# GpSimd instead of ScalarE copies the first two graphs' W1; the weights' spread and b2 products stand behind those graphs' products

### What does this kernel compute?

```python
x = x + gnn(layernorm(x), adj, ...)                 # first part
# second part, xl = layernorm(x), (B, S, D) = (64, 128, 128), E = 8, F = 256
logits = mean(xl, axis=1) @ Wr + br
rw = softmax(logits)
scale = where(rw.sum(0) * S > capacity, capacity / (rw.sum(0) * S), 1.0)
rw = softmax(rw * scale)
top_w, top_i = top_k(rw, 2);  top_w = softmax(top_w)
h = gelu(xl @ W1[e] + b1[e])
y = h @ W2[e] + b2[e]
out = sum over the two experts of top_w * y
x = x + layernorm(out + xl) * gamma + beta
```

### Which lines change?

VectorE makes a third, small table (`first_at`) straight from the indices of the first two graphs, each address on its graph's partition. GpSimd reads two addresses from partition 0, copies two blocks of W1, and does the same from partition 1. ScalarE makes no copies any more. On TensorE the second spread (the weights) and the transpose stand behind the hidden products of the first two graphs, with the b2 products after them, and the addresses of W2 are loaded behind those.

```diff
@@ -164,6 +164,8 @@
         w1_at = sb("w1_at", [1, GRAPHS * TOP], I32)
         w2_at = sb("w2_at", [1, GRAPHS * TOP], I32)
         iota_e = sb("iota_e", [GRAPHS, E])
+
+        first_at = sb("first_at", [FIRST, TOP], I32)
         denseT = sb("denseT", [E, GRAPHS])
         bias2 = sb("bias2", [GRAPHS, D])
 
@@ -206,7 +208,7 @@
         bias2_ready, bias2_out = sem("bias2_ready"), sem("bias2_out")
         bias2_in = [sem(f"bias2_in{n}") for n in range(2)]
 
-        first_picked = sem("first_picked")
+        first_ready, first_picked = sem("first_ready"), sem("first_picked")
         w1_moved = [sem(f"w1_moved{j}") for j in range(PICKS)]
         h_in_psum, gelu_done, e_in_psum = sem("h_in_psum"), sem("gelu_done"), sem("e_in_psum")
         res_ready, first_res_in_psum, first_res_ready = (
@@ -232,6 +234,12 @@
         def graph(tensor, b):
 
             return tensor[:, bass.ds(b * D, D)]
+
+        def first_places(engine, b):
+            _, values = nc.values_load_multi_w_load_instructions(
+                first_at[b:b + 1, 0:TOP], engines=[engine], min_val=0, max_val=(E - 1) * W1C,
+                skip_runtime_bounds_check_because="top-2 of E experts")
+            return values
 
         def places(engine, table, first, graphs, stride):
 
@@ -443,6 +451,16 @@
                 nc.gpsimd.tensor_tensor(rstd[:, par, cut], z_var[:, par, cut],
                                         neg_half[:, cut], ALU.pow).then_inc(z_rstd_ready, 1)
 
+
+            pool.wait_ge(w1_in, 16)
+            pool.wait_ge(cols_ready, 2)
+            pool.wait_ge(first_ready, 1)
+            for b in range(FIRST):
+                at = first_places(mybir.EngineType.Pool, b)
+                for k in range(TOP):
+                    op = nc.gpsimd.tensor_copy(w1_pick[:, b, k, :], w1_sb[:, bass.ds(at[k], W1C)])
+                op.then_inc(first_picked, 1)
+
             pool.wait_ge(late_w_in, 16 * 5)
             pool.wait_ge(experts_ready, 3)
             for n in range(2):
@@ -565,17 +583,6 @@
                                  scale=r1[:, 5:6]).then_inc(route_act, 1)
 
             nc.scalar.preload_act_table(ACT.Gelu)
-
-            act.wait_ge(experts_ready, 1)
-            act.wait_ge(w1_in, 16)
-            act.wait_ge(cols_ready, 2)
-            at = places(mybir.EngineType.Activation, w1_at, 0, FIRST, W1C)
-            for b in range(FIRST):
-                for k in range(TOP):
-                    op = nc.scalar.activation(w1_pick[:, b, k, :],
-                                              w1_sb[:, bass.ds(at[b * TOP + k], W1C)], ACT.Copy)
-                op.then_inc(first_picked, 1)
-
 
             def gelu(g, j):
                 b = g * G + j
@@ -772,6 +779,8 @@
             then(vec.tensor_tensor(rt[:, 4, :], rt[:, 2, :], rt[:, 7, :], ALU.mult))
             then(vec.max(rt[:, 9, :], rt[:, 4, :]))
             then(vec.max_index(top_at[:, :], rt[:, 9, :], rt[:, 4, :]))
+            vec.tensor_scalar(first_at[:, :], top_at[0:FIRST, 0:TOP], float(W1C), None,
+                              ALU.mult).then_inc(first_ready, 1)
             then(vec.tensor_scalar(columns(3), rt[:, 9, 0:1], -1.0, None, ALU.mult), False)
             then(vec.tensor_copy(picked[:, TOP:2 * TOP], top_at[:, 0:TOP]))
             dve.wait_ge(const_ready, 3)
@@ -1030,11 +1039,14 @@
 
             spread(b_w, TOP, 12)
             keep_busy(b_v, WARM[3])
-            spread(b_t, 0, 18)
-            pe.wait_ge(route_dve, 21)
-            nc.tensor.transpose(b_s[0:E, 0:GRAPHS], rt[:, 12, :],
-                                ident[0:GRAPHS, 0:GRAPHS]).then_inc(route_pe, 1)
-            keep_busy(b_v, WARM[4])
+            def later_tables():
+
+                spread(b_t, 0, 18)
+                pe.wait_ge(route_dve, 21)
+                nc.tensor.transpose(b_s[0:E, 0:GRAPHS], rt[:, 12, :],
+                                    ident[0:GRAPHS, 0:GRAPHS]).then_inc(route_pe, 1)
+                keep_busy(b_v, WARM[4])
+
             def first_bias2():
 
                 pe.wait_ge(route_dve, 22)
@@ -1047,8 +1059,6 @@
                                           start=True, stop=True)
                 op.then_inc(first_res_in_psum, 1)
 
-            pe.wait_ge(w2_in, 16)
-            pe.wait_ge(experts_ready, 2)
             pe.wait_ge(xlT_ready, GROUPS)
 
             def hidden(g, j):
@@ -1084,14 +1094,19 @@
 
             def group_step(g, lagging):
                 first = 0 if lagging else LAG
-                at = places(mybir.EngineType.PE, w2_at, g * G + first - LAG, G - first, FC * D)
+                if lagging:
+                    at = places(mybir.EngineType.PE, w2_at, g * G - LAG, G, FC * D)
                 for j in range(G):
                     if not lagging and j == G - 1:
                         pe.wait_ge(experts_ready, 3)
                         pe.wait_ge(bias2_ready, 1)
                     hidden(g, j)
-                    if g == j == 0:
+                    if not lagging and j == FIRST - 1:
+                        later_tables()
                         first_bias2()
+                        pe.wait_ge(w2_in, 16)
+                        pe.wait_ge(experts_ready, 2)
+                        at = places(mybir.EngineType.PE, w2_at, 0, G - first, FC * D)
                     if j >= first:
                         n = TOP * (j - first)
                         if isinstance(g, int) and g == 1 and j == 0:
```

### Where does the old version spend its time?

How to read it: one execution, slowest core, us unless ns; L and a number is a source line. 1 busy time by engine, 2 the same in 40 slices (tenths; PEclk the granted TensorE clock), 3 DMA queues, 4 the chain that set the end, 5 groups by cost and what they waited for, 6 DMA issues and landing times.

```text
span 261.1 us, 6700 instructions
## 1 busy us (share of the span) xinstructions
PE 245.5 (94%) x1774; PEld 213.7 (82%) x1774; DVE 205.1 (79%) x883; ACT 175.5 (67%) x556; POOL 172.8 (66%) x312
## 2 busy tenths in 40 slices
PE   8799999999999999979699999999999999999980
PEld 6467777777777777758469999999999999999980
DVE  3355878988888877786731699999999999999995
ACT  1368989989999999982353666666666666666640
POOL 6886499899999999648010555566655566655553
PEclk9999999999999999999856999999999999999997
DMA  6733323443332222482125676766767776877412
GB/s 199 188 107 77 111 80 98 147 126 118 123 121 82 84 80 84 158 243 76 49 82 176 207 227 210 230 224 193 216 204 235 239 233 204 237 229 222 115 36 80
DMA packets 50331, 40.15 MB, mean 154 GB/s; under 512 B 3691, under 2 KB 45766, under 8 KB 50294
## 3 DMA queue, kind: packets, MB, share of 16 engines
q1 hardware_dynamic: 48000, 35.77, 43.5%
q10 hardware_dynamic: 2198, 3.75, 5.3%
q0 software_dynamic: 96, 0.20, 0.2%
HBM read 14.90 MB, written 4.23 MB: 73 GB/s over the span
## 4 chain that ended last, share of the span: by engine, by line
PE 77%; DVE 7%; POOL 6%; issue 3%; ACT 3%; DMA 1%; POOLq 0%; SPq 0%; DVEq 0%; ACTq 0%
PE bank_q L1066 6%; PE bank_k L1066 6%; PE bank_p L1066 6%; PE bank_v L1077 6%; PE bank_w L1077 5%; PE bank_y L1066 5%; PE bank_t L1077 5%; PE bank_s L1077 5%; PE bank_q L984 4%; PE bank_v L984 4%; PE bank_k L984 4%; PE bank_w L942 4%; PE bank_s L942 4%; PE bank_y L942 4%; PE bank_p L934 4%
## 5 line engine op out<-in xcount | busy, mean ns | idle before, releaser
L862 DVE SCALAR_TENSOR_TENSOR x_res<-xl_res,rstd,x_res 128x128 f32<-128x128 f32 x64 | 35.8, 594 | 1.0 <-POOL rstd L443 0.8
L440 POOL TENSOR_SCALAR z_var<-mv 128x2 f32<-128x2 f32 (+1 forms) x33 | 6.5, 196 | 43.0 <-DVE mv L847 43.0
L395 POOL TENSOR_TENSOR rstd<-ln_var,neg_half 128x8 f32<-128x8 f32 (+1 forms) x21 | 28.3, 1349 | 0.0
L378 POOL TENSOR_SCALAR xn<-x_res,neg_mean,rstd 128x128 f32<-128x128 f32 x64 | 27.7, 448 | 0.5
L432 POOL TENSOR_TENSOR x_res<-x_res,beta_bc 128x512 f32<-128x512 f32 x16 | 21.6, 1350 | 9.3 <-DVE w_bc L807 9.3
L378 POOL TENSOR_SCALAR xl<-x_res,neg_mean,rstd 128x128 f32<-128x128 f32 x60 | 26.0, 447 | 1.6
L587 ACT ACTIVATE hT<-bank_k,w_pick 128x128 f32<-128x128 f32 x64 | 18.3, 368 | 13.2 <-PE bank_k L1066 13.2
L428 POOL TENSOR_TENSOR xl_res<-xl_res,b2bc 128x512 f32<-128x512 f32 x15 | 20.3, 1357 | 9.1 <-DMA b2bc<-bias_scratch 9.1
L587 ACT ACTIVATE hT<-bank_q,w_pick 128x128 f32<-128x128 f32 x64 | 18.2, 368 | 11.9 <-PE bank_q L1066 11.9
L587 ACT ACTIVATE hT<-bank_y,w_pick 128x128 f32<-128x128 f32 x64 | 18.3, 368 | 10.7 <-PE bank_y L1066 10.7
L587 ACT ACTIVATE hT<-bank_p,w_pick 128x128 f32<-128x128 f32 x64 | 18.3, 368 | 10.2 <-PE bank_p L1066 10.2
(11 more groups left out here) (131 smaller groups left out, 677.6 us busy)
## 6 DMA issues: line engine op xcount, KB each, us to landing
w_pick<-w_sb SPq DMA_DIRECT2D x124, 129.0 KB, 2.7
x_res<-in_x SPq DMA_DIRECT2D x16, 256.0 KB, 3.6
adj_sb<-in_adj SPq DMA_DIRECT2D x16, 256.0 KB, 3.2
xl_res<-xl SPq DMA_DIRECT2D x16, 256.0 KB, 2.3
out<-x_res SPq DMA_DIRECT2D x15, 256.0 KB, 3.1
b2bc<-bias_scratch ACTq DMA_DIRECT2D x14, 256.0 KB, 3.6
w_sb<-in_L_ffn_W SPq DMA_DIRECT2D x1, 1024.0 KB, 5.7
b2bc<-bias_scratch SPq DMA_DIRECT2D x1, 256.0 KB, 3.5
```

The lines of the kernel that those rows point to most:

```text
L378: op = nc.gpsimd.tensor_scalar(dst[:, j * D:(j + 1) * D], graph(x_res, g * G + j), neg_mean[:, par, at:at + 1], rstd[:, par, at:at + 1], A ...
L395: nc.gpsimd.tensor_tensor(rstd[:, par, lo:hi], ln_var[:, par, lo:hi], neg_half[:, lo:hi], ALU.pow).then_inc(ln_ready, 1)
L862: vec.scalar_tensor_tensor(graph(x_res, b), graph(xl_res, b), rstd[:, b // G % 2, b % G:b % G + 1], graph(x_res, b), ALU.mult, ALU.add).th ...
```

### What were the times without the change?

| | us |
|---|---|
| median of 3 runs | 263.54 (262.68 to 263.66) |
| profiled execution, its own time | 262.93 |
| profiled execution, span | 261.1 |
| TensorE matmul busy | 245.5 (94%) |
| VectorE busy | 205.1 (79%) |
| ScalarE busy | 175.5 (67%) |
| GpSimd busy | 172.8 (66%) |

### What happened to the run time?

New time over old: 0.996, so close to no change.

The changed kernel takes 262.13 us (median of 20 runs, 260.88 to 263.37) against 263.38 us (262.43 to 264.10, 20 runs) for the kernel before: ratio 0.996, 95% interval 0.9943 to 0.9977. It is 1.25 us faster, where 1.6 us had been forecast. The execution with the trace took 261.61 us, with a span of 259.8 us.

The account below looks back on a forecast made before the run. TensorE was taken as the bound from the first products on. Durations cancelled (1.4 us won, about 1.4 given back); a clock rise 2 to 6 us earlier saved about 1.6 us, giving 261.9 us, range 260.3 to 263.9.

Parts of the forecast that it names:

- a rise 2 to 6 us earlier: TensorE's clock, which rose near 142.3 us before the change, was expected to rise 2 to 6 us earlier.
- Half a microsecond for each: Time saved per microsecond by which TensorE's clock rises earlier: half a microsecond, about 1.6 us in the likeliest case.
- its likeliest gain: Whole kernel: about 1.6 us saved by the earlier clock rise, in the case held most likely.
- By durations the sum is zero: First graphs' products on TensorE: start 1.4 us earlier, about 1.4 us given back between products, so zero by durations alone.
- ScalarE's table load and copies on the chain: Between VectorE's indices and TensorE's first products: table load and four W1 copies (131.77, 1.34 us), taken off by the change.
- work in a gap ahead of the first products: Before the change, the spread of the weights (0.79 us) ran on TensorE in the gap before the first products.
- a start near 129.5 us and a first pair of copies near 130.6 us: GpSimd's W1 copies: 0.3 to 0.4 us estimated for 128x258, second pair near 131.5, register loads included.
- TensorE's filler product: Ahead of the first products: holds TensorE until 131.72, moved about 0.17 us by VectorE's extra multiply; products start near 131.9.
- the way in which the change could end slower: GpSimd's register loads over a microsecond each graph, clock rise delayed some 3 us, end near 265.2 us; chance of slower 0.11.
- TensorE for the bound: From the first graph's products at 133.29 us to the end, TensorE's gain comes off the time nearly one for one.

### Why was the prediction right in its direction and size, and wrong in parts of its chain?

**The main cause.** The changed kernel is 1.25 us faster mainly because TensorE's clock comes back to 2.4 GHz earlier in many of its executions. In the traced executions it rose at 136.0 us instead of 142.3 us, after the clock had fallen at about 129.1 and 128.6 us. With filler products that kept the clock up all through the routing stage, and SyncE's copies of W1 ahead of the store of the b2 table, the kernel without the change took 259.29 us (6 runs) and with it 259.64 us (5 runs): with no slow stretch left to shorten, no gain is measured in whole times. With that order of SyncE and the clock left alone the change was worth some 2.4 us (ratios 0.9913 and 1.0004). So most of the gain is the clock; about half a microsecond is not, as told below. The prediction named this cause and expected a rise 2 to 6 us earlier; the trace shows 6.3 us.

**Half a microsecond for each: held.** Eight products of a graph took 1.71 us at 1.2 GHz and 0.89 us at 2.4 GHz in a steady run. With a rise 6.3 us earlier, TensorE was 3.0 us ahead of the kernel before by 141 us of the span, more than the 1.6 us that the prediction had as its likeliest gain at the end.

**It doesn't come in every execution.** The same TensorE order rose at 136.0 us in one traced execution and at about 142.9 us in another (one with SyncE's copies moved), and that one took 262.88 us, where the kernel before took 263.25 us in the median of the runs taken with it. Over 20 runs the mean granted clock of the changed kernel lay between 0.964 and 0.982; the 13 runs at 0.974 or above took 261.9 us in the mean, the other seven 262.7 us. In 40 runs of the kernel before it never passed 0.970. A mean of 0.974 over 260 us leaves room for at most 13.5 us at 1.2 GHz, the idle end of the execution included; the traced kernel before had 13.7 us of it around the routing stage and more at the end, so (an estimate) the slow stretch was shorter in at least 13 of the 20. The Trainium skill, "TensorE: Matmul & The Clock Gate", section "Part 1: The HAM clock gate", says that the monitor behind the clock is free-running and isn't reset when a kernel starts, so that the point of the rise varies by about half a microsecond. These traces agree that it varies, but not with that size: the two rises lie 6.9 us apart, at 136.0 and 142.9 us. That the free-running monitor is the reason isn't shown here.

**By durations the sum is zero: too low by about half a microsecond.** The prediction had 1.4 us won at the start and 1.4 us given back by the tables that now stand between products. The start came 1.43 us earlier in the chain, as forecast. Less was given back. In the traced execution with the late rise, graph 2's products stood 10.04 us behind the search for the indices, against 10.75 us before the change, with the clock still low in both; 0.7 us was left. Graph 6's stood at 19.21 against 19.10 us, the clock having risen 0.8 us later behind the search than before. With the clock held up, the traces have graph 2's products 0.9 us and the end of the span 0.5 us earlier behind the search with the change (127.4 against 127.9 us).

**Why the start was late before: wrong.** The prediction put ScalarE's table load and copies on the chain and named them as what the change takes away. With GpSimd's copies and TensorE's order of before, graph 0's products started 4.46 us after the search for the indices, not earlier than the 4.29 us with ScalarE's copies, and the kernel took 263.92 us, ratio 1.0026 (1.0004 to 1.0049). In the kernel before, ScalarE's pair of copies for graph 0 was ready at 132.50 us (0.73 us for two, from 131.77 us). The spread of the weights and the transpose, which wait for VectorE's tables, ended on TensorE at 132.87 us and its address loads 0.42 us later, at 133.29 us. The row names "ACT w_pick" for those 0.42 us, but they stayed 0.42 us, named "issue", when ScalarE copied nothing. With the new order alone ScalarE's copies did become the limit (a wait of 0.92 us for them), the start was 0.65 us earlier, and the ratio 1.0033 (1.0014 to 1.0053). Only both together moved the start by 1.5 us. The prediction had listed the spread as work in a gap ahead of the first products, and so did not ask what it was holding up.

**GpSimd: late by a little, and it did not matter.** The estimate was a start near 129.5 us and a first pair of copies near 130.6 us. The first copy began at 130.44 us, 1.0 us after its table was written, and one copy took 0.40 us, so the pair was there at 131.2 us and the second pair at 131.96 us instead of 131.5. TensorE's filler product ended at 131.86 us, as forecast, and set the start. GpSimd's address loads, named as the way in which the change could end slower, lie within that 1.0 us and cost nothing.

**What it missed: 1.5 us given back in the DMA queue.** The prediction took TensorE for the bound from the first products to the end, so that what was won there would come off the time nearly one for one. Of the 3.0 us won by 141 us, 1.4 us reached the end. The b2 products moved back, the store of their table moved with them (136.30 to 137.28 us), and SyncE issued the copies of W1 for graphs 4 to 7 behind that store, while TensorE had become 3 us earlier. The products of graph 5 waited 0.28 us and those of graph 6 0.78 us for their copies, the gaps in the weight loads being 0.47 and 0.97 us; graph 6's copy took 3.60 us to land. When the copies of graphs 4 and 5 were issued ahead of the store, and those of 6 and 7 ahead of the first broadcast load, the changed kernel took 261.29 us, ratio 0.9913 (0.9884 to 0.9942). The same move in the kernel before gave 1.0004 (0.9984 to 1.0023). So the change exposed a wait that had not been there. That the forecast was near the measured time is in part luck: this miss went against a rise earlier, and durations better, than its likeliest case had them.

**What stays open.** Three traces show where the clock rose with the new TensorE order: at 136.0 and 142.9 us, and at 137.7 us with ScalarE's copies; for the other runs there is only the mean clock. It goes with the time but doesn't fix it: with the new order alone three runs had a mean clock of 0.974 to 0.976 and still took over 264 us. The mean holds the idle end of an execution too, and the first 15 us of the span, ahead of anything that was changed, move the traces against each other by up to 1.7 us. Why the clock rises early in one execution and late in another, and what the early rise is worth in a mean execution, isn't shown.

### What carries over to other kernels?

When a short stretch of small dependent steps drops TensorE's clock, price it first: here fillers that kept the clock at 1.00 gave 3.6 us (ratio 0.986), about three times what the restructured stage gave, and left about half a microsecond of the restructuring, seen in traces only. When whole times of one kernel spread by more than the effect, count from an instruction just ahead of the change, here the search for the indices. A row's releaser is inferred; before taking it away, add up when its own work ended, and what the waiting engine did itself just ahead, here a transpose and address loads. And when a producer is moved back while its consumers move forward, look at every transfer that is queued behind the producer's output.

### What did the runs show of the hardware?

- The clock's return did not follow the instructions alone: with one TensorE order it rose 6.9 us after its fall in one execution (129.1 to 136.0 us) and 13.6 us after it in another (129.3 to 142.9 us), and with ScalarE's copies 10.2 us (127.5 to 137.7 us).
- A copy of 128x258 f32 took 0.40 us on GpSimd and on ScalarE; four in a row took 1.52 and 1.34 us. In four traces VectorE's multiply of 64x128 f32 took 0.38 to 0.40 us while GpSimd copied, and 0.28 us when it did not.
- The granted clock fell behind the last product too: in the changed kernel's trace TensorE's work ended at 252.4 us, and the clock was 0.50 from 256 us to the end of the span. A mean clock over an execution counts that stretch.
